# Normed rows kept in free K/V places, Z turned first, GpSimd steps counted by a semaphore, proj made in three parts

## The diff under test

Normed rows of chunk n are written into the XT place that chunk n+1 will fill (its K and V are no longer read then), and no longer into one buffer; only the last chunk keeps the old one. The transposes of x are issued behind that of Z, one after the other. VectorE makes the low part of Z before that of x. GpSimd waits on a semaphore that its own steps count instead of draining. The 16 units of proj are made 10, 3 and 3 instead of 12 and 4. The first gate weight is rounded behind the softmax of chunk 0, the first up weight, now loaded by GpSimd's queue, behind that of chunk 1, and the half weights one chunk later. At the start of down, the loads of the normed rows and of f take turns in another order.

```diff
--- before.py
+++ after.py
@@ -44,7 +44,8 @@
 SLOT0 = {0: 0, 1: 0, 2: 4, 3: 4}
 SIDE = {0: 1, 1: 0, 2: 0, 3: 1}
 
-NPFIRST = 12
+NPFIRST = 10
+NPMID = 13
 UNITS = [u for d in range(DC) for u in (("x", 0, d), ("k", 0, d))]
 UNITS += [("v", 0, d) for d in range(DC)]
 UNITS += [("x", 1, d) for d in range(DC)]
@@ -151,8 +152,8 @@
     PT = [at(f"PT{i}", [128, 8, 128], F16, R + (16 + 2 * i) * KB) for i in range(NPT)]
     RESB = [at(f"RES{i}", [128, D], F32, f) for i, f in enumerate((R + 32 * KB, R + 40 * KB, Q_OFF + 8 * KB, Q_OFF))]
     RES = [RESB[b] for b in RBUF]
-    XHL = at("XHL", [128, 2 * D], BF16, R + 48 * KB)
-    XH, XL = XHL[:, 0:D], XHL[:, D:2 * D]
+    XHLB = at("XHL", [128, 2 * D], BF16, R + 48 * KB)
+    XHL = [XT[:, LQ[n + 1], :] for n in range(NCHUNK - 1)] + [XHLB[:]]
     Z32 = at("Z32", [128, 512], F32, R + 56 * KB)
     Z12 = at("Z12", [128, 1024], F16, R + 58 * KB)
     Z1, Z2 = Z12[:, 0:512], Z12[:, 512:1024]
@@ -197,7 +198,7 @@
     s_st = [sem(f"piece_in{i}") for i in range(NRING)]
     s_x1, s_unit, s_mm = sem("x_hi_made"), sem("unit_made"), sem("proj_step_done")
     s_hi, s_v, s_split = sem("evict_hi"), sem("v_biased"), sem("evict_lo")
-    s_ws0 = sem("early_weight_in")
+    s_ws0, s_ws1 = sem("early_gate_in"), sem("early_up_in")
     s_pst = [sem(f"proj_split_out{i}") for i in range(2)]
     s_pj = [sem(f"proj_split_in{i}") for i in range(2)]
     s_add = sem("blocks_added")
@@ -222,7 +223,7 @@
     s_fl = [sem(f"f_in{i}") for i in range(NFR)]
     s_dsc, s_accin = sem("down_scale_in"), sem("normed_in")
     s_ln2, s_y, s_yv, s_out = sem("ln2_stats"), sem("y_made"), sem("y_last_half"), sem("y_out")
-    s_mv = sem("ln_moments")
+    s_mv, s_nt = sem("ln_moments"), sem("newton_step")
 
     def need(e, s, v):
         if v > 0:
@@ -265,8 +266,6 @@
         for p in range(2):
             e.wait_ge(s_pst[p], 16 * 8)
         e.dma_start(out=WS[0][:], in_=gu_d[0][0]).then_inc(s_ws0, 16)
-        e.wait_ge(s_q0, 1)
-        e.dma_start(out=WS[0][:], in_=gu_d[1][0]).then_inc(s_ws0, 16)
 
         def turn_p(n):
             for gi in range(G0[n], G0[n + 1]):
@@ -279,8 +278,9 @@
         def turn_x(n):
             e.wait_ge(s_Z, n + 1)
             e.wait_ge(s_xl, n + 1)
+            need(e, s_xt, 16 * n)
             xt = XT[:, LQ[n], :].rearrange("p (b k)->p b k", b=2 * DC)
-            e.dma_start(out=xt, in_=XHL[:], transpose=True).then_inc(s_xt, 16)
+            e.dma_start(out=xt, in_=XHL[n], transpose=True).then_inc(s_xt, 16)
 
         def turn_z(n):
             need(e, s_P, 4 * (n - 1))
@@ -291,9 +291,9 @@
         for n in range(NCHUNK):
             for k in AHEAD[n]:
                 turn_p(k)
+            turn_z(n)
             if n >= 3:
                 turn_x(n - 3)
-            turn_z(n)
         for n in range(NCHUNK - 3, NCHUNK):
             turn_x(n)
 
@@ -593,10 +593,12 @@
         evict(6)
         units("x", 3, range(DC))
         evict(7)
-        units("p", 0, range(NPFIRST, 16))
+        units("p", 0, range(NPFIRST, NPMID))
         evict(8)
-        for m in range(2):
-            e.wait_ge(s_ws0, 16 * (m + 1))
+        units("p", 0, range(NPMID, 16))
+
+        def early_weight(m):
+            e.wait_ge(s_ws0 if m == 0 else s_ws1, 16)
             round_e4m3(e, GU[0][m][:], WS[0][:], MQ[:]).then_inc(s_q0, 1)
 
         def half_weight(k):
@@ -658,21 +660,24 @@
 
         def x_low(n):
             e.wait_ge(s_xn, n + 1)
-            e.tensor_tensor(XL, RES[n][:], XH, SUB).then_inc(s_xl, 1)
+            e.tensor_tensor(XHL[n][:, D:2 * D], RES[n][:], XHL[n][:, 0:D], SUB).then_inc(s_xl, 1)
 
         row_max(0)
         p_low(0)
+        early_weight(0)
         evict(9)
         for n in range(NCHUNK):
             for k in AHEAD[n]:
                 row_max(k)
             for k in AHEAD[n]:
                 p_low(k)
-            if n < 4:
-                half_weight(n)
+            if n == 0:
+                early_weight(1)
+            elif n < 5:
+                half_weight(n - 1)
+            z_low(n)
             if n >= 3:
                 x_low(n - 3)
-            z_low(n)
             if n >= 1:
                 resid_norm(n - 1)
         x_low(NCHUNK - 3)
@@ -818,8 +823,8 @@
 
         def normalize(n):
             e.wait_ge(s_ln, n + 1)
-            need(e, s_xt, 16 * n)
-            e.activation(XH, RES[n][:], AF.Identity, bias=NMR[n % 2], scale=RSTD[n % 2])
+            e.wait_ge(s_Z, min(n + 2, NCHUNK))
+            e.activation(XHL[n][:, 0:D], RES[n][:], AF.Identity, bias=NMR[n % 2], scale=RSTD[n % 2])
             e.activation(RES[n][:], RES[n][:], AF.Identity, bias=NMR[n % 2], scale=RSTD[n % 2]).then_inc(s_xn, 1)
 
         x_high(0)
@@ -867,14 +872,15 @@
             load_f(fl)
         e.wait_ge(s_F, NSEQ)
         e.dma_start(out=DSCB[:], in_=dsc_d).then_inc(s_dsc, 16)
+        done_f = NFR
         for c in range(8):
             lq = 4 + c if c < 4 else c - 4
-            e.wait_ge(s_U, NSEQ)
             e.wait_ge(s_xst[RBUF[7 - lq]], 16 * RUSE[7 - lq])
             e.dma_start(out=ACC[:, c, :], in_=xn_sc[lq]).then_inc(s_accin, 16)
-            for k in range(2):
-                load_f(NFR + 2 * c + k)
-        for fl in range(NFR + 16, 4 * NLOAD):
+            for _ in range(0 if c < 4 else 5):
+                load_f(done_f)
+                done_f += 1
+        for fl in range(done_f, 4 * NLOAD):
             load_f(fl)
         for c in range(8):
             e.wait_ge(s_ln2, c + 1)
@@ -887,19 +893,20 @@
     def gpsimd_program(e):
         def rstd_of(mv, k):
             need(e, s_xn, k - 1)
-            e.tensor_scalar(VE, mv[:, 1:2], EPS, None, ADD)
-            e.drain()
+            need(e, s_ln, k)
+            at0 = 8 * k
+            e.tensor_scalar(VE, mv[:, 1:2], EPS, None, ADD).then_inc(s_nt, 1)
+            e.wait_ge(s_nt, at0 + 1)
             e.tensor_scalar(YR.bitcast(I32), VE.bitcast(I32), -0.5, RSQRT_MAGIC, MUL, ADD)
-            e.tensor_scalar(NH, VE, -0.5, None, MUL)
-            for _ in range(3):
-                e.drain()
-                e.tensor_scalar(TR, YR, YR, NH, MUL, MUL)
-                e.drain()
-                e.tensor_scalar(YR, TR, 1.5, YR, ADD, MUL)
-            e.drain()
+            e.tensor_scalar(NH, VE, -0.5, None, MUL).then_inc(s_nt, 1)
+            for i in range(3):
+                e.wait_ge(s_nt, at0 + 2 + 2 * i)
+                e.tensor_scalar(TR, YR, YR, NH, MUL, MUL).then_inc(s_nt, 1)
+                e.wait_ge(s_nt, at0 + 3 + 2 * i)
+                e.tensor_scalar(YR, TR, 1.5, YR, ADD, MUL).then_inc(s_nt, 1)
+            e.wait_ge(s_nt, at0 + 8)
             e.tensor_copy(RSTD[k % 2], YR)
             e.tensor_scalar(NMR[k % 2], mv[:, 0:1], YR, -1.0, MUL, MUL).then_inc(s_ln, 1)
-            e.drain()
 
         e.wait_ge(s_unit, 8)
         e.dma_start(out=BK, in_=bk_d).then_inc(s_const, 16)
@@ -922,6 +929,8 @@
             load_resid(half)
             for g in (half, 2 + half):
                 e.dma_start(out=PJ[:, 4 * g:4 * g + 4, :], in_=prj_sc[:, 4 * g:4 * g + 4, :]).then_inc(s_pj[half], 16)
+        e.wait_ge(s_q0, 1)
+        e.dma_start(out=WS[0][:], in_=gu_d[1][0]).then_inc(s_ws1, 16)
         e.wait_ge(s_q0, 2)
         for h in range(2):
             hs = slice(h * 1024, h * 1024 + 1024)
```

## The program it belongs to

```python
Q = x @ WQ.T + bQ                       # x: (4, 2048, 2048), 16 heads of 128
K = (x @ WK.T + bK), V = (x @ WV.T + bV)  # 4 groups of 128, tiled to 16
scores = einsum('btd,bsd->bts', Q, K)    # one score matrix over all of d, causal
attn = softmax(scores) / sqrt(128)
x = layernorm(x + (attn @ V) @ proj)
gate = silu((x @ e4m3(gate_w)) * gate_scale)
up = (x @ e4m3(up_w)) * up_scale
x = layernorm(x + ((gate * up) @ e4m3(down_w)) * down_scale)
```

## Baseline

| what | value |
|---|---|
| time, median of 3 runs | 2532.49 us (2530.06 to 2538.79) |
| profiled execution: its time, its span | 2533.54 us, 2532.0 us |
| span of the other cores | 2510.7 to 2530.0 us |
| mean granted clock, core 0 | 0.981 |
| TensorE, VectorE, ScalarE, GpSimd busy | 95%, 62%, 9%, 2% |
| TensorE busy in 340 to 360, 440 to 460, 560 to 700 us | 18.14 of 20, 6.89 of 20, 140.00 of 140 us |
| granted clock in the same stretches | 1.00, 0.74, 1.00 |
| DMA busy share, 400 to 500 us by twenties | 0.92, 0.87, 0.77, 0.82, 0.96 |
| wait of TensorE for the second half of KV (line 565) | 2.6 us |
| waits of TensorE for f from memory (line 473), in down | 6.1 us |

### One profiled run, no edit

The page is one execution under the profiler, slowest core; times in us unless marked ns, Lnnn a source line. Parts: engine busy times, 40 slices in busy tenths (PEclk is TensorE's granted clock), DMA queues, the critical chain, the costliest instruction groups (busy, mean ns, idle before and its releaser), DMA issues.

```text
span 2532.0 us, 30623 instructions; the slowest of 8 cores (2510.7 to 2532.0 us)
## 1 busy us (share of the span) xinstructions
PE 2411.3 (95%) x10994; PEld 1084.0 (43%) x11056; DVE 1579.4 (62%) x2166; ACT 226.4 (9%) x326; POOL 56.3 (2%) x138
## 2 busy tenths in 40 slices
PE   8997976589999999999999999999999999999998
PEld 3443432234444444444444444444444444444443
DVE  8765576436665566566556556656577495684865
ACT  3131232310000000000000000000000000000002
POOL 0000011210000000000000000000000000000000
PEclk9998988799999999999999999999999999999999
DMA  9976667852122122122222222322159447275563
GB/s 250 229 215 187 208 143 127 188 150 100 67 83 84 67 78 89 67 83 100 100 92 99 101 84 92 103 97 92 67 171 327 151 146 237 83 217 174 157 193 133
DMA packets 161877, 343.77 MB, mean 136 GB/s; under 512 B 71984, under 2 KB 72032, under 8 KB 145088
## 3 DMA queue, kind: packets, MB, share of 16 engines
q1 hardware_dynamic: 139168, 245.41, 32.9%
q10 hardware_dynamic: 17568, 68.69, 8.2%
q0 software_dynamic: 4992, 27.72, 3.5%
HBM read 290.91 MB, written 35.65 MB: 129 GB/s over the span
## 4 chain that ended last, share of the span: by engine, by line
PE 79%; DMA 10%; DVE 5%; issue 2%; ACT 1%; DVEq 1%; SPq 1%; ACTq 0%; POOLq 0%
PE BANK L448 26%; PE BANK L447 26%; PE BANK L474 10%; PE BANK L473 9%; PE BANK L484 3%; PE BANK L483 3%; DMA XT<-XHL 3%; DMA STG<-wq 2%; DMA FR<-f_sc 1%; DMA prj_sc<-PSPL 1%; DMA STG<-prj 1%; DMA STG<-x_t 1%; DVEq L549 1%; DVE STG L541 1%; DVE STG L538 1%
## 5 line engine op out<-in xcount | busy, mean ns | idle before, releaser
L702 DVE SCALAR_TENSOR_TENSOR FF<-BANK,USC,SG 128x512 f32<-128x512 f32 x96 | 71.8, 748 | 483.4 <-PE BANK L448 483.4
L474 PE MATMUL BANK<-WD,FR 128*128 128x512 bf16 x896 | 340.6, 380 | 2.7 <-DMA FR<-f_sc 1.0
L473 PE MATMUL BANK<-WD,FR 128*128 128x512 bf16 x860 | 326.9, 380 | 6.1 <-DMA FR<-f_sc 6.1
L447 PE MATMUL BANK<-XT,GA 128*128 128x512 bf16 x768 | 292.8, 381 | 6.9 <-DMA XT<-XHL 6.9
L448 PE MATMUL BANK<-XT,GA 128*128 128x512 bf16 x768 | 292.7, 381 | 0.0
L447 PE MATMUL BANK<-XT,UB 128*128 128x512 bf16 x768 | 291.3, 379 | 0.0
L447 PE MATMUL BANK<-XT,GB 128*128 128x512 bf16 x768 | 291.3, 379 | 0.0
L447 PE MATMUL BANK<-XT,UA 128*128 128x512 bf16 x768 | 291.3, 379 | 0.0
L448 PE MATMUL BANK<-XT,UB 128*128 128x512 bf16 x768 | 291.2, 379 | 0.0
L448 PE MATMUL BANK<-XT,UA 128*128 128x512 bf16 x768 | 291.2, 379 | 0.0
L448 PE MATMUL BANK<-XT,GB 128*128 128x512 bf16 x768 | 291.2, 379 | 0.0
(11 more groups left out here) (132 smaller groups left out, 2859.0 us busy)
## 6 DMA issues: line engine op xcount, KB each, us to landing
FR<-f_sc ACTq DMA_DIRECT2D x112, 512.0 KB, 5.5
RAW<-down SPq DMA_DIRECT2D x192, 256.0 KB, 4.6
WS<-gate SPq DMA_DIRECT2D x47, 1024.0 KB, 5.0
WS<-up SPq DMA_DIRECT2D x47, 1024.0 KB, 5.0
STG<-x_t SPq DMA_DIRECT2D x64, 256.0 KB, 5.4
STG<-wq SPq DMA_DIRECT2D x64, 256.0 KB, 5.2
STG<-prj SPq DMA_DIRECT2D x64, 256.0 KB, 4.5
f_sc<-FR SPq DMA_DIRECT2D x28, 512.0 KB, 2.9
```

The lines of the kernel that those rows point to most:

```text
L447: e.matmul(bank[:], lw, XT[:, k0:k0 + 4, d * 128:d * 128 + 128], start=d == 0, stop=False)
L473: e.matmul(BANK[c][:], f[:, 0, cs], WD[t % NOUT][:], start=ix == 0, stop=False)
L474: mm = e.matmul(BANK[c][:], f[:, 1, cs], WD[t % NOUT][:], start=False, stop=False)
L702: e.scalar_tensor_tensor(ff[:], BANK[2 * (sq % 4) + 1][:], USC[:, ic:ic + 1], SG[sq % 2][:], MUL, MUL).then_inc(s_fu, 1)
```

## Measured

New time over old: 0.9887, so faster.

| | before | after |
|---|---|---|
| time | 2532.81 us (6 runs, 2530.06 to 2538.79) | 2504.01, 2504.15 and 2506.22 us |
| ratio, 95% interval | | 0.9887 [0.9863, 0.9912], 28.6 us less |
| profiled execution, slowest core | 2532.0 us (core 0) | 2502.5 us (core 5) |
| the median of its eight cores | 2521.3 us | 2477.3 us |
| the fastest of its eight cores | 2510.7 us | 2458.8 us |

Three further executions of the changed kernel (2832.51 to 2864.5 us) had one die at a granted clock near 0.86; they, and the like executions of the other kernels, are left out of every comparison.

A forecast was written before the change was run, and what follows sets the result against it. From about 250 to 548 us nothing was taken as saturated for long; TensorE ends the span, so its lost waits are gains. 17 + 22 + 1 = 40 us less gave about 2492 us, range 2474 to 2512.

The forecast's parts named there:

- The attention tail: TensorE's waits for Z, residual sums and the end: separate buffers and Z first save about 22 of 60.6 us.
- The early stage: Ninth projection phase and chunk 0 softmax: x-block wait 14.0 to about 1 us, exponentials' 11.1 us gone; net about 17.
- Two losses that the sum allowed for: Gate rounding before V's eviction: V wait from 2.6 to about 6 us, chunk 0's output projection waiting some 4 for Z.
- The reordered loads of f: Loads of f: the new order may save another 1 us of the 6.1 us wait.
- The strongest way to the other side: Transposes, residual loads and stores crowd, early rounding delays every chunk by 20 us; about 2545 us, chance of slower 0.03.

The follow-up runs named there:

- the tail's half of the change alone: The changed kernel with proj again 12 and 4 and both early weights before chunk 0's row maxima; ratio 0.9931 to the kernel before, 17.5 us less.
- The early half by itself: The kernel before with only proj in 10, 3, 3 and the first gate and up weights rounded behind the softmax of chunks 0 and 1; ratio 0.9939.

## Looking back

### Why the prediction was right, and which term of it was not

The forecast was 2492 us with a range of 2474 to 2512; the kernel took 2504.2 us (2532.8 before), 28.6 us less where 40 were forecast. The sign and the range held; two terms of the sum were mis-sized, and one loss was left out.

On the slowest core of the profiled executions the gain is 29.5 us, and it is made up otherwise than forecast. Up to the first output projection 4.4 us were lost, where 17 were to be won; from there to the first product of down 25.6 us were won (22 forecast), and in down 8.3 (1 forecast). So it is in part luck that the time lies in the range: the later stages brought 10.9 us more than forecast, half of the 21.4 us by which the early stage missed.

**The attention tail (22 us forecast): right in mechanism, near in size.** The waits for Z, for the residual sums and for the last transpose of x made 60.6 us on the slowest core before and 39.4 after, 21.2 less. With the tail's half of the change alone, which holds the reordered loads of f too, the kernel took 17.5 us less (ratio 0.9931 [0.9906, 0.9956]) where the forecast for both was 23; the median core won about 30 us by it, but the slowest did not. The reason given, the single buffer for normed rows, is shown. In the kernel before, ScalarE waited 102.6 us for the transposes of x before it could write the next rows, and in the changed kernel not at all. With one buffer put back and all else changed, the kernel took 1.0094 [1.0060, 1.0128] times as long as before, ScalarE waited 125.6 us for the transposes of x on a slow core, and TensorE 76.5 us for the residual sums. (Four cores had a low granted clock early in that execution; the four without it still took 2525.4 to 2535.4 us, against 2458.8 to 2502.5 in the changed kernel.) So Z ahead of x and GpSimd's counted steps bring nothing without the separate buffers; what each adds beside them was not measured. The split among the waits was not foreseen: that for Z went from 29.5 to 1.2 us, while that for the residual sums rose from 24.2 to 34.9.

**The early stage (17 us forecast): on the slowest core, the step that failed.** The waits that it was to remove went to nothing: 16.1 us for the x blocks and 11.1 us for the exponentials. Two losses that the sum allowed for did not come: the wait for V was to rise from 2.6 us to about 6 and went to nothing, and the waits for Z, some 4 us for chunk 0 alone by the forecast, were 1.2 us in all. What the sum left out is what an earlier softmax collides with. P of chunks 0 and 1 is now transposed from 287 us on, while GpSimd's queue issues seven loads of 1 MB between 284 and 299 us. A transpose of P took up to 50.6 us to land (at most 6.9 us on the slowest core before), and TensorE waited 34.0 us for them on the slowest core, 7.1 on the best. The first output projection, forecast 17 us earlier, came 13.2 us earlier on the median core and 4.4 us later on the slowest. That these loads are the cause is shown: with the residual and proj loads held back until P was turned, every transpose of P landed within 13.8 us and TensorE waited at most 1.0 us for P. Holding back the up weight's load alone left waits of 5.0 to 20.1 us. The early half by itself was still worth 15.4 us (ratio 0.9939 [0.9919, 0.9959]), so on average over executions its term was nearly right; in the profiled executions of this half alone and of the changed kernel, the slowest core was the one with the longest wait for P (31.3 and 34.0 us).

The Trainium skill, "DMA: Bandwidth & Descriptors", section "SWDGE vs HWDGE vs iDMA", states that transfers issued from GpSimd and from the sync engine feed different queues inside the same DMA engines, which take turns among them. The trace agrees with the sharing: between 300 and 340 us SyncE's transposes and GpSimd's loads overlapped, with a DMA share of 1.04 to 1.51; how the engines take turns no run here shows.

**The spread over the cores: not in the forecast at all, and the main reason why 40 became 28.6.** The change took 44.0 us from the median core, more than forecast, and 29.5 us from the slowest. Before, the eight cores lay within 21.3 us; now they lie within 43.7 in this execution, and within 35.2 and 32.7 in the other two. In the changed kernel the slowest core began the output projection 23.9 us behind the median core (358.9 and 335.0 us), where the waits for P stand, and ended 25.2 us behind it; the time from there to the first gate product (138.1 and 136.2 us) hardly differs.

But P's transposes are not the only ones that do it, nor the main ones. With the early half alone the cores spread by 18.1 to 31.5 us (11.1 to 25.2 before on the same chip); with the tail's half alone, where no core waited over 4.5 us for P, by 30.3 to 38.8. There the slowest core (2506.3 us) lost 25.0 us in a single wait for Z: a transpose of x took 31.6 us to land and kept SyncE busy while Z, ready at 465.25 us, was issued only at 479.08. The three fastest cores (2476.0 to 2478.3 us) had no transpose of x over 16.6 us. With the separate buffers these transposes take longer to land: at most 22.0 us before, up to 31.1 in the changed kernel. The sum was made from the rows of one core, and says nothing on that.

**Would the time have been 2492 without the wait for P? Not by removing that wait alone.** With it taken away, and Z of chunk 0 made ahead of the up weight, the ratio was 0.9897 [0.9859, 0.9935], no better than 0.9887. The output projection began 10 us earlier on the best core and then waited 12.6 us for the residual sums; VectorE still waited for a half weight ahead of them, and both kernels reached the same matmul at 357.6 and 357.7 us. That experiment also moved the loads that VectorE needs, so it does not bound what a better order could bring.

**The reordered loads of f (1 us forecast): too low.** The waits for f fell from 7.1 us to nothing, and down took 607.3 us in place of 615.6 on the slowest core. The forecast took a sixth of the wait without a reason from the trace.

**The strongest way to the other side** (transposes, loads and stores crowd together, 2545 us) was half right: the crowding came and is the largest new wait, but it did not reach every chunk.

What stays open: why a transpose is stretched on one core and not on its neighbours, which run the same list within a few microseconds. Traffic of the other cores was not varied.

The main cause, outright: normed rows that no longer wait for one buffer (about 30 us off the median core, with the reordered loads of f), and a softmax that no longer waits for two weight roundings (14.7 us off it), took 44.0 us off the median core together. A wider spread over the cores gave a third of that back where the metric is read; on the slowest core of the profiled execution it was 34.0 us of waiting for stretched transposes of P beside GpSimd's loads.

### What to carry to other kernels

Before moving a stage earlier, list the transfers that run at its new time and not only the engines: here 30 us of waits were removed, and up to 34 us of waiting for small transposes beside 7 MB of loads took their place. Where the metric is the slowest of several cores, read the waits of all of them before and after; a change can win 44 us on the median core and 29 on the one that counts. One buffer between a producer and a slow transfer sets a serial chain, and reordering around it can make things worse (1.0094) until the buffer is split. A drain on GpSimd also waits for the transfers that GpSimd has issued (up to 11.46 us here); a semaphore that counts its steps does not (0.16 us).

### What the runs showed of the hardware

Transposes on the DMA queue, and the plain transfers beside them, are stretched far beyond what their size suggests. The transpose of one chunk's normed rows (1 MB) lands in 6.7 us at its shortest and in 23.3 us at its longest on the slowest core of the changed kernel, and one of P (256 KB or less) in 2.5 and in 50.6 us. It is not peculiar to transposes: the first up weight's load (1 MB), issued in the same stretch, took 42.5 us there, where the weight loads of the same size had a median of 4.9 us. Even at its shortest a transpose was the slower: on the slowest core of the kernel before, the 1 MB transposes landed in 7.4 us at the shortest and plain stores of 1 MB in 4.4 (medians 9.2 and 4.7 us). The Trainium skill, "Advanced Engine Details and Errata", section "X-Bar Transpose (TRN2)", says "TRN2 transpose DMAs are as fast as regular DMAs"; these rows do not agree, and the measurement decides.

A drain on GpSimd waits for the transfers that GpSimd itself has issued. In the kernel before, the step behind the first drain of each chunk began up to 11.46 us late, at 452.31 us on the slowest core; the residual load that the same queue had issued at 432.00 us had taken 20.1 us, that is until 452.1:

```profile
L918 POOL DMA_DIRECT2D RES<-x_own x1: 532/532/532, 432.0 to 432.0; - x1
...
DMA to landing us min/median/max: 20.1/20.1/20.1
```

It is so on all eight cores: in chunks 2 to 7 each of the 48 such steps began 0.1 to 1.1 us after the last transfer of its own queue had landed, and in chunk 1, with nothing of its own in flight, 0.26 us after the step ahead of it. (In chunk 0 it was 2.80 us on every core; what that is was not looked into.) With a counted semaphore in place of the drain the same step began 0.16 us behind the one ahead of it, at 440.28 us, while a residual load issued at 435.30 us was in flight for 13.1 us.
